# Two small tiles in front instead of one at each end, a bias computed as spare columns, and an earlier drain of t1

## The chip, the cores and the metric

The kernel runs on the 8 cores of one Trainium2 chip, one image to a core, with nothing exchanged between them. The metric is the device time of the slowest core in microseconds. Each core has a tensor engine (TensorE, PE in the rows, with its weight loads as PEld), VectorE (DVE), ScalarE (ACT), GpSimd (POOL), SyncE (SP), which here only issues transfers, and 16 DMA engines.

## The reference

For an image x of 256 channels and 80 x 80 pixels:

```python
h = (x - bn_mean) * (bn_gamma * inv) + bn_beta
X = rfft2(h); Y = X * (alpha_real + 1j * alpha_imag); h = irfft2(Y)
res2 = h
t = conv1x1(h, pi_w, pi_b)
y = gelu(dwconv3(t, dw_w, dw_b))               # 3 x 3, one filter per channel
y = conv1x1(y, fpw_w, fpw_b)
y = gelu(conv1x1(y, ffn1_w, ffn1_b))           # 512 channels
y = conv1x1(y, ffn2_w, ffn2_b)
h = conv1x1(y, po_w, po_b) + res2
out = conv1x1(h, post_w, post_b) + x
```

Everything is float32. alpha is one complex number per channel, so the Fourier part is h times its real part plus a fixed linear map along each row (an 80 x 80 matrix) times its imaginary part.

## The kernel before, in words

The image is cut along its rows into 14 tiles of 4 or 6 rows (`TILE_ROWS`, line 29), that is 320 or 480 pixels; 256 channels are two chunks of 128 partitions (KC = 2), 512 are four (KE = 4). Neighbouring 1x1 convolutions are merged on the chip at the start: w1 is fpw and ffn1, w2 is ffn2, po and post (by way of p, the product of po and post), and the biases are merged likewise, into b1 and b_out. b_out is post_b + post(po_b) + p(ffn2_b). Every float32 matrix product of the main part is three products of a high and a low half (`products`, line 325: high with high, high with low, low with high), so every operand has to be split into such halves first.

A tile t goes through these steps:

- z: the map along rows, 16 short matrix instructions on TensorE (line 354), from xw, a copy of x that has pixels on the partitions. ScalarE applies the batch norm to x (affine, line 554), VectorE adds z to it (res2, line 779). For tiles 0 and 1 it is the other way round (lines 544 and 773).
- res_h on ScalarE and res_l on VectorE (lines 565 and 788): the halves of that sum. For tiles 0 and 1 chunk by chunk, later both chunks at once.
- t1: 12 products with pi. ScalarE drains each chunk twice (take_t1): into t1_sb, the image with a border (line 580), and, scaled by the middle tap, into acc (line 582).
- the 8 other taps of the 3 x 3 filter: 16 instructions on VectorE (line 816), two chunks in turn. The last three taps need the first row of the tile that follows. Then Gelu and g1_h on ScalarE (lines 592 and 595), g1_l on VectorE (line 823).
- w1: 24 products in four chunks (f_ps), each drained by a Gelu (line 608); per two chunks g2_h on ScalarE (line 612) and g2_l on VectorE (line 830).
- post and w2: 12 and 24 products into out_ps. For tiles 0 to 11 ScalarE drains them (line 622), GpSimd's queue adds x by a transfer, and SyncE stores. For the last two VectorE adds x and bias from a loaded copy (line 841), chunk by chunk.

The order on each engine is written out by hand up to about tile 6 and is then a loop over n, in which TensorE does t1 of tile n-1, z of tile n and w1, post and w2 of tile n-4. The engines hold one another only by semaphores; an instruction that waits holds all that is behind it on its engine. Around the change the written order of TensorE (lines 482 to 518) is: t1(0), z(2) first chunk, t1(1), the merge of p, z(2) second chunk, the merge of w2 (16 instructions of line 470), z(3) first chunk, w1(0) chunks 0 to 2, z(3) second chunk, w1(0) chunk 3, the matrix instructions for b_out (line 419), t1(2), z(4), t1(3), post(0), w2(0), z(5), w1(1) chunks 0 and 1, z(6), w1(1) chunks 2 and 3, t1(4), post(1), w2(1), w1(2) and so on. A float32 matrix instruction that isn't split is two in the trace.

The loads of the start stand in SyncE's queue in this order: the raw weights of w1, xw of tile 0, pi, x of tile 0, xw of tile 1, x of tile 1, xw of tile 2, the raw weights of w2, x of tile 2.

Of the kernel before, what the change touches and what calls it, by code (L numbers as in the profile page):

```python
# [28 lines left out]
TILE_ROWS = [4] + [6] * 12 + [4]  # L29
# [60 lines left out]
def conv_block_program(nc, x, xw, vec, toep, raw_pi, raw_w1, raw_w2, out):  # L90
# [15 lines left out]
    with ctx:  # L106
# [59 lines left out]
        b_out_ps = out_ps[0][:, 0:2 * KC]  # L166
# [21 lines left out]
        b_out_made, b_out_taken = sem("b_out_made"), sem("b_out_taken")  # L188
# [134 lines left out]
        def _(pe):  # L323
# [73 lines left out]
            def post_stage(t):  # L397
                if not exists(t):
                    return
                if t == 0:  # L400
                    pe.wait_ge(post_split, 2)
                    pe.wait_ge(w2_split, 2)
                    pe.wait_ge(b_out_taken, 1)
                for c in range(KC):
# [4 lines left out]
                    mov = [[m[:, t % RES_SLOTS, k, 0:npx(t)] for m in (res_h, res_l)] for k in range(KC)]  # L409
                    products(out_ps[c][:, 0:npx(t)], [chunk(post_hl, k, c) for k in range(KC)], mov, True, False)  # L410


            def make_b_out():
                pe.wait_ge(p_copied, 1)
                pe.wait_ge(w2_split, 1)
                for o in range(KC):
# [112 lines left out]
        def _(act):  # L529
# [470 lines left out]
```

## Time and profile before

| | us |
|---|---|
| time, median of 2 runs | 259.88 (259.67 to 260.09) |
| the profiled execution | 260.01 |
| its span, slowest core | 258.2 (cores 256.8 to 258.2) |
| busy: TensorE | 252.6 |
| busy: VectorE | 221.5 |
| busy: ScalarE | 176.6 |

The span runs from the first to the last instruction of the slowest core. The difference of 1.8 us to the execution's time lies outside it. The granted clock of TensorE is 0.998 to 1.000 of full speed on all cores. A busy TensorE is not a TensorE at its peak, since its instructions overlap; what tells more here is where it is idle.

### The profile page before, as it was taken

The numbers are of one execution on the slowest core, as the hardware profiler recorded it, in microseconds if no ns is written. First come the engines' busy times: TensorE is split into PE (matmuls) and PEld (weight loads), VectorE is DVE, ScalarE is ACT, GpSimd is POOL, SyncE is SP. The second block draws the span as 40 slices with busy tenths as digits, with TensorE's granted clock in tenths as the row PEclk, the third lists the DMA queues.
The fourth block names the chain that finished last, engine by engine and source line by source line (L and its number), as shares of the span: only waits on it lengthen the run. The fifth ranks groups of instructions, "written<-read, shape, count | busy, mean of one in ns | idle before, by whom it ended". The sixth has DMA issues, their size and how long they took to land.

```text
span 258.2 us, 3630 instructions; the slowest of 8 cores (256.8 to 258.2 us)
## 1 busy us (share of the span) xinstructions
PE 252.6 (98%) x1306; PEld 221.2 (86%) x1306; DVE 221.5 (86%) x340; ACT 176.6 (68%) x261; POOL 16.1 (6%) x21
## 2 busy tenths in 40 slices
PE   7999899999999999999999999999999999999995
PEld 5788799998888888888888888888888888888895
DVE  2569999999999999999799798897996999978332
ACT  4469798869658687696585876975857585656450
POOL 1000000002100101001001001010010010101000
PEclk9999999999999999999999999999999999999999
DMA  6999554023575461651744505106033042354521
GB/s 141 267 324 307 199 159 160 7 77 48 130 152 157 68 173 73 138 174 15 150 148 75 179 0 81 75 5 148 3 57 95 3 76 77 57 143 86 146 79 51
DMA packets 14520, 29.07 MB, mean 113 GB/s; under 512 B 1167, under 2 KB 12295, under 8 KB 14375
## 3 DMA queue, kind: packets, MB, share of 16 engines
q1 hardware_dynamic: 10960, 22.97, 28.7%
q0 software_dynamic: 3264, 5.74, 14.5%
q8 instruction: 10, 0.16, 0.3%
q10 hardware_dynamic: 279, 0.14, 0.2%
q14 instruction: 7, 0.06, 0.1%
HBM read 22.29 MB, written 6.55 MB: 112 GB/s over the span
## 4 chain that ended last, share of the span: by engine, by line
PE 87%; DMA 5%; DVE 3%; ACT 1%; issue 1%; SPq 1%; DVEq 0%
PE out_ps L331 40%; PE f_ps L331 27%; PE t_ps L331 12%; PE z_ps L354 7%; DMA x_sb<-in_x 5%; DVE acc_sb L816 2%; PE out_ps L419 1%; ACT acc_sb L582 0%; ACT acc_sb L592 0%; ACT t_sb L580 0%; SPq L250 0%; SPq L280 0%; DVE g_l L823 0%; SPq L279 0%; DVE x_sb L773 0%
## 5 line engine op out<-in xcount | busy, mean ns | idle before, releaser
L816 DVE SCALAR_TENSOR_TENSOR acc_sb<-t_sb,vecs,acc_sb 128x480 f32<-128x480 f32 (+1 forms) x224 | 139.5, 686 | 0.6 <-ACT acc_sb L582 0.6
L608 ACT ACTIVATE g_sb<-f_ps,b 128x480 f32<-128x480 f32 (+1 forms) x56 | 35.7, 639 | 36.9 <-PE f_ps L331 36.8
L830 DVE TENSOR_TENSOR g_l<-g_sb,g_h 128x960 fp32r<-128x960 f32 (+1 forms) x28 | 31.0, 1108 | 17.2 <-ACT g_h L612 17.2
L331 PE MATMUL f_ps<-g_h,w_h 128*128 128x480 f32 (+1 forms) x112 | 42.3, 377 | 0.4 <-DVE g_l L823 0.4
L331 PE MATMUL f_ps<-g_h,w_l 128*128 128x480 f32 (+1 forms) x112 | 41.4, 370 | 0.0
L331 PE MATMUL out_ps<-g_l,w_h 128*128 128x480 f32 (+1 forms) x112 | 41.4, 369 | 0.0
L331 PE MATMUL out_ps<-g_h,w_l 128*128 128x480 f32 (+1 forms) x112 | 41.3, 369 | 0.0
L331 PE MATMUL f_ps<-g_l,w_h 128*128 128x480 f32 (+1 forms) x112 | 41.3, 369 | 0.0
L331 PE MATMUL out_ps<-g_h,w_h 128*128 128x480 f32 (+1 forms) x112 | 41.2, 368 | 0.0
L354 PEld LDWEIGHTS z_ps<-toep_sb,xw_sb 120*128 120x128 f32 (+1 forms) x224 | 27.1, 192 | 3.0 <-issue 1.3
L354 PE MATMUL z_ps<-toep_sb,xw_sb 120*128 120x120 f32 (+1 forms) x224 | 27.8, 276 | 1.0 <-DMA xw_sb<-in_xw 0.5
L622 ACT ACTIVATE xres_sb<-out_ps,b_out 128x480 f32<-128x480 f32 (+1 forms) x24 | 15.4, 652 | 18.2 <-PE out_ps L331 18.2
L612 ACT ACTIVATE g_h<-g_sb 128x960 fp32r<-128x960 f32 (+1 forms) x28 | 27.2, 970 | 0.9
L940 POOL DMA_DIRECT2D xres_sb<-in_x x12 | 14.6, 1214 | 184.4 <-ACT xres_sb L622 184.4
L331 PEld LDWEIGHTS f_ps<-g_h,w_h 128*128 128x128 f32 x112 | 21.1, 188 | 3.3 <-issue 0.5
L331 PEld LDWEIGHTS out_ps<-g_h,w_h 128*128 128x128 f32 x112 | 21.0, 188 | 3.1 <-issue 0.3
L331 PEld LDWEIGHTS out_ps<-g_h,w_l 128*128 128x128 f32 x112 | 21.0, 188 | 2.8
L331 PEld LDWEIGHTS f_ps<-g_l,w_h 128*128 128x128 f32 x112 | 21.0, 188 | 2.7
L331 PEld LDWEIGHTS out_ps<-g_l,w_h 128*128 128x128 f32 x112 | 21.0, 188 | 2.7
L331 PEld LDWEIGHTS f_ps<-g_h,w_l 128*128 128x128 f32 x112 | 21.0, 188 | 2.6
L580 ACT ACTIVATE t_sb<-t_ps,vecs 128x480 f32<-128x480 f32 (+1 forms) x26 | 17.0, 653 | 5.7 <-PE t_ps L331 5.6
L331 PE MATMUL out_ps<-res_h,post_l 128*128 128x480 f32 (+1 forms) x56 | 20.7, 370 | 0.0
(80 smaller groups left out, 350.5 us busy)
## 6 DMA issues: line engine op xcount, KB each, us to landing
xw_sb<-in_xw SPq DMA_DIRECT2D x12, 512.0 KB, 6.0
x_sb<-in_x SPq DMA_DIRECT2D x12, 480.0 KB, 6.7
out<-xres_sb SPq DMA_DIRECT2D x12, 480.0 KB, 2.8
xres_sb<-in_x POOLq DMA_DIRECT2D x11, 480.0 KB, 5.7
t_sb<-in_raw_w SPq DMA_DIRECT2D x1, 1024.0 KB, 14.7
xw_sb<-in_xw SPq DMA_DIRECT2D x2, 320.0 KB, 5.7
x_sb<-in_x SPq DMA_DIRECT2D x2, 320.0 KB, 6.6
g_sb<-in_raw_w SPq DMA_DIRECT2D x2, 256.0 KB, 4.1
```

The costliest lines, as they stand in the source:

```text
L331: ins = mm(dst, stat[i][a], mov[i][b], start=(first and i == 0 and p == 0), stop=(last and i == n - 1 and p == len(PASSES) - 1))
L354: last = mm(z[:, 1 - e, g * rows * HW:(g + 1) * rows * HW], xw_sb[0:rows * HW, t % XW_SLOTS, 2 * g + e, c * 128:(c + 1) * 128], toep_sb[0: ...
L419: last = mm(b_out_ps[:, 2 * o:2 * o + 1], w[:, q, o * 128:(o + 1) * 128], v(b, q), start=(i == 0 and q == 0), stop=(i == 1 and q == KC - 1))
L580: activation(t1_rows([t], k), image_rows(src), ACT.Identity, bias=v("pi_b", k)).then_inc(t1_taken, 1)
L608: activation(g2_sb[:, c, 0:npx(t)], f1_ps[c % 2][:, 0:npx(t)], ACT.Gelu, bias=b1[:, c:c + 1]).then_inc(gelu2_done, 1)
L612: activation(g2_h[:, two, 0:npx(t)], g2_sb[:, two, 0:npx(t)], ACT.Copy).then_inc(g2_h_done, 1)
L622: activation(xres_sb[:, t % 2, k, 0:npx(t)], out_ps[k][:, 0:npx(t)], ACT.Identity, bias=b_out[:, k:k + 1]).then_inc(out_taken, 1)
L816: stt(a, t1_rows(tiles, k, dh, dw), tap_w(dh, dw, k), a, ALU.mult, ALU.add) \
L830: tt(g2_l[:, two, 0:npx(t)], g2_sb[:, two, 0:npx(t)], g2_h[:, two, 0:npx(t)].bitcast(f32), ALU.subtract).then_inc(g2_l_done, 1)
L940: pool.dma_start(xres_sb[:, t % 2, :, 0:npx(t)], rows_of(x, t), accum_op=ALU.add) \
```

## The change

It has four parts.

- The tiles are of 4, 4 and then twelve times 6 rows, so tile 1 has 4 rows instead of 6 and tile 13 has 6 instead of 4. The number of tiles stays.
- po's bias goes through post with the data: tile 0 gets two spare columns that hold po_b, written as high and low half by two small instructions each on ScalarE and VectorE at the start. Post of tile 0 works on 322 columns, and ScalarE adds the result to b_out ahead of the drain of tile 0.
- ffn2's bias is a product of its own, 8 instructions in the trace, 64 columns wide, right behind the merge of w2 and into a bank of t1, in place of 16 of one column behind w1 of tile 0.
- ScalarE drains the first chunk of t1 of tile 0 ahead of res_h of tile 1, the second behind it.

```diff
-TILE_ROWS = [4] + [6] * 12 + [4]
+TILE_ROWS = [4] * 2 + [6] * 12
+BIAS_COLUMNS = 2
...
-        b_out_ps = out_ps[0][:, 0:2 * KC]
+        b_out_ps = t1_ps[0][:, 0:BIAS_WIDE * KC]
+        po_bias_ps = [ps[:, npx(0):npx(0) + 1] for ps in out_ps]
+        bias_columns = slice(npx(0), npx(0) + BIAS_COLUMNS)
...
-                    part = 128 if TILE_ROWS[t] == ROWS else TILE_ROWS[t] // GROUPS * HW
+                    part = 128 if TILE_ROWS[t] == ROWS and exists(t + 1) else TILE_ROWS[t] // GROUPS * HW
...
@@ t1_stage
+                if t == 2:
+                    pe.wait_ge(b_out_taken, 1)
@@ post_stage
-                    pe.wait_ge(b_out_taken, 1)
+                    pe.wait_ge(po_b_high, 1)
+                    pe.wait_ge(po_b_low, 1)
+                columns = npx(t) + (BIAS_COLUMNS if t == 0 else 0)
...
-                    mov = [[m[:, t % RES_SLOTS, k, 0:npx(t)] for m in (res_h, res_l)] for k in range(KC)]
-                    products(out_ps[c][:, 0:npx(t)], [chunk(post_hl, k, c) for k in range(KC)], mov, True, False)
+                    mov = [[m[:, t % RES_SLOTS, k, 0:columns] for m in (res_h, res_l)] for k in range(KC)]
+                    products(out_ps[c][:, 0:columns], [chunk(post_hl, k, c) for k in range(KC)], mov, True, False)
@@ make_b_out
-                pe.wait_ge(w2_split, 1)
+                wait_for(pe, t1_taken, 1, 2 * KC, 2)
                 for o in range(KC):
-                    for i, (w, b) in enumerate(((r_p, "ffn2_b"), (r_post, "po_b"))):
-                        for q in range(KC):
-                            last = mm(b_out_ps[:, 2 * o:2 * o + 1], w[:, q, o * 128:(o + 1) * 128], v(b, q),
-                                      start=(i == 0 and q == 0), stop=(i == 1 and q == KC - 1))
+                    for q in range(KC):
+                        last = mm(b_out_ps[:, BIAS_WIDE * o:BIAS_WIDE * (o + 1)], r_p[:, q, o * 128:(o + 1) * 128],
+                                  v("ffn2_b", q).to_broadcast([128, BIAS_WIDE]), start=(q == 0), stop=(q == KC - 1))
@@ the order of TensorE
             make_w2(1)
+            make_b_out()
             z_stage(3, 0, 1)
             w1_stage(0, 0, 3)
             z_stage(3, 1, 2)
             w1_stage(0, 3, KE)
-            make_b_out()
@@ take_out, ScalarE
+                    if t == 0:
+                        activation(b_out[:, k:k + 1], po_bias_ps[k], ACT.Identity, bias=b_out[:, k:k + 1]) \
+                            .then_inc(b_out_whole, 1)
+                        act.wait_ge(b_out_whole, k + 1)
...
+            def po_bias_high():
+                act.wait_ge(vecs_loaded, 16)
+                for k in range(KC):
+                    last = activation(res_h[:, 0, k, bias_columns], v("po_b", k).to_broadcast([128, BIAS_COLUMNS]),
+                                      ACT.Copy)
+                last.then_inc(po_b_high, 1)
@@ the order of ScalarE
             bn_root()
+            po_bias_high()
...
             affine_z(1)
+            take_t1(0, 0, 1)
             res_high(1)
-            take_t1(0)
+            take_t1(0, 1, 2)
             take_t1(1)
@@ VectorE
+            def po_bias_low():
+                dve.wait_ge(po_b_high, 1)
+                for k in range(KC):
+                    last = tt(res_l[:, 0, k, bias_columns], v("po_b", k).to_broadcast([128, BIAS_COLUMNS]),
+                              res_h[:, 0, k, bias_columns].bitcast(f32), ALU.subtract)
+                last.then_inc(po_b_low, 1)
...
             bn_program()
+            po_bias_low()
...
             split_g1(0)
+            take_b_out()
...
             res2(3)
-            take_b_out()
```

In these rows x12 and the like count instructions of the program. ScalarE in the first 20 us, before: L544 is affine_z, L565 res_h, L580 and L582 are the pair of drains of a t1 chunk.

```order
L565 ACTIVATE res_h<-x_sb 128x320 x2
L544 ACTIVATE xres_sb<-z_ps,bn 128x480 x2
L565 ACTIVATE res_h<-x_sb 128x480 x2
L580 ACTIVATE t_sb<-f_ps,vecs 128x4x80
L582 ACTIVATE acc_sb<-f_ps,bn,vecs 128x320
L580 ACTIVATE t_sb<-f_ps,vecs 128x4x80
L582 ACTIVATE acc_sb<-f_ps,bn,vecs 128x320
L580 ACTIVATE t_sb<-t_ps,vecs 128x6x80
L582 ACTIVATE acc_sb<-t_ps,bn,vecs 128x480
```

The same place in the changed kernel (L552, L573, L588 and L590 are the same four):

```order
L573 ACTIVATE res_h<-x_sb 128x320 x2
L552 ACTIVATE xres_sb<-z_ps,bn 128x320 x2
L588 ACTIVATE t_sb<-f_ps,vecs 128x4x80
L590 ACTIVATE acc_sb<-f_ps,bn,vecs 128x320
L573 ACTIVATE res_h<-x_sb 128x320 x2
L588 ACTIVATE t_sb<-f_ps,vecs 128x4x80
L590 ACTIVATE acc_sb<-f_ps,bn,vecs 128x320
L588 ACTIVATE t_sb<-t_ps,vecs 128x4x80
L590 ACTIVATE acc_sb<-t_ps,bn,vecs 128x320
L588 ACTIVATE t_sb<-t_ps,vecs 128x4x80
L590 ACTIVATE acc_sb<-t_ps,bn,vecs 128x320
```

One pair of drains now stands ahead of the second res_h, and all of tile 1 has 320 columns.

TensorE around b_out, before. L470 is the merge of w2, L354 z of tile 3, L419 the bias, and the last row begins t1 of tile 2.

```order
L470 MATMUL out_ps<-t_sb 128x256 x8
L354 MATMUL z_ps<-toep_sb,xw_sb 128x120 x4
...
L331 MATMUL f_ps<-g_h,w_l 128x320
L331 MATMUL f_ps<-g_l,w_h 128x320
L419 MATMUL out_ps<-vecs,t_sb 128x1 x8
L331 MATMUL t_ps<-res_h,pi_h 128x480
```

In the changed kernel (L478 the merge, L427 the bias, L358 z of tile 3):

```order
L478 MATMUL out_ps<-t_sb 128x256 x8
L427 MATMUL t_ps<-vecs,t_sb 128x64 x4
L358 MATMUL z_ps<-toep_sb,xw_sb 128x120 x4
L335 MATMUL f_ps<-g_h,w_h 128x320
...
L335 MATMUL f_ps<-g_h,w_l 128x320
L335 MATMUL f_ps<-g_l,w_h 128x320
L335 MATMUL t_ps<-res_h,pi_h 128x480
```

The bias has moved from between w1 of tile 0 and t1 of tile 2 to between the merge of w2 and z of tile 3.

VectorE behind the taps of tile 0, before. L801 splits w2, L788 makes res_l (of tiles 2 and 3), L816 are taps of tile 1, L779 adds z of tile 3.

```order
L788 TENSOR_TENSOR res_l<-x_sb,res_h 128x960
L801 TENSOR_TENSOR w_l<-out_ps,w_h 128x512
L816 SCALAR_TENSOR_TENSOR acc_sb<-t_sb,vecs,acc_sb 128x480 x4
L795 TENSOR_TENSOR post_l<-t_sb,post_h 128x512
L816 SCALAR_TENSOR_TENSOR acc_sb<-t_sb,vecs,acc_sb 128x480 x2
L779 SCALAR_TENSOR_TENSOR x_sb<-z_ps,bn,x_sb 128x480 x2
L761 TENSOR_TENSOR b_out<-out_ps,vecs 128x2
L816 SCALAR_TENSOR_TENSOR acc_sb<-t_sb,vecs,acc_sb 128x480 x2
L788 TENSOR_TENSOR res_l<-x_sb,res_h 128x960
L816 SCALAR_TENSOR_TENSOR acc_sb<-t_sb,vecs,acc_sb 128x480 x2
L830 TENSOR_TENSOR g_l<-g_sb,g_h 128x2x320
```

In the changed kernel (L822, L809, L837 and L800 are the same):

```order
L782 TENSOR_TENSOR b_out<-t_ps,vecs 128x2
L822 TENSOR_TENSOR w_l<-out_ps,w_h 128x512
L809 TENSOR_TENSOR res_l<-x_sb,res_h 128x960
L822 TENSOR_TENSOR w_l<-out_ps,w_h 128x512
L837 SCALAR_TENSOR_TENSOR acc_sb<-t_sb,vecs,acc_sb 128x320 x4
L816 TENSOR_TENSOR post_l<-t_sb,post_h 128x512
L837 SCALAR_TENSOR_TENSOR acc_sb<-t_sb,vecs,acc_sb 128x320 x2
L800 SCALAR_TENSOR_TENSOR x_sb<-z_ps,bn,x_sb 128x480 x2
L837 SCALAR_TENSOR_TENSOR acc_sb<-t_sb,vecs,acc_sb 128x320 x2
L809 TENSOR_TENSOR res_l<-x_sb,res_h 128x960
L837 SCALAR_TENSOR_TENSOR acc_sb<-t_sb,vecs,acc_sb 128x320 x2
```

The taps of tile 1 have 320 columns instead of 480, and the sum for b_out stands ahead of the split of w2.

## Rows read from the trace of the kernel before

**Rows 1.** The page, its first lines: busy us, share of span, instructions

```profile
span 258.2 us, 3630 instructions; the slowest of 8 cores (256.8 to 258.2 us)
...
PE 252.6 (98%) x1306; PEld 221.2 (86%) x1306; DVE 221.5 (86%) x340; ACT 176.6 (68%) x261; POOL 16.1 (6%) x21
```

**Rows 2.** Busy us by engine in stretches of the span, one stretch

```profile
29.75:255.40 225.65, 225.60 (x1168) 199.68 (x1168) 202.06 (x291) 157.57 (x230) 15.03 (x14) 1.00 0.38 92
```

**Rows 3.** The chain that ended last: start us, length us, what

```profile
34.48 1.68 PE out_ps L419 x16
...
40.66 2.64 PE t_ps L331 x12
...
48.58 1.91 PE z_ps L354 x16
...
67.94 3.90 PE f_ps L331 x18
...
233.48 5.20 PE f_ps L331 x24
238.69 7.82 PE out_ps L331 x36
246.50 3.58 PE f_ps L331 x24
250.08 5.28 PE out_ps L331 x36
```

**Rows 4.** Timeline of VectorE: start us, us, what, idle before, releaser

```profile
16.57 1.35 DVE L773 SCALAR_TENSOR_TENSOR x_sb<-x_sb,bn,xres_sb 128x480 f32<-128x480 f32 x2 [1.97 <-DMA x_sb<-in_x]
...
20.45 7.03 DVE L816 SCALAR_TENSOR_TENSOR acc_sb<-t_sb,vecs,acc_sb 128x320 f32<-128x320 f32 x15 [0.38 <-ACT acc_sb L582]
...
38.79 1.15 DVE L788 TENSOR_TENSOR res_l<-x_sb,res_h 128x960 fp32r<-128x960 f32 x1
...
49.94 1.37 DVE L779 SCALAR_TENSOR_TENSOR x_sb<-z_ps,bn,x_sb 128x480 f32<-128x480 f32 x2
...
66.10 1.16 DVE L823 TENSOR_TENSOR g_l<-acc_sb,g_h 128x960 fp32r<-128x960 f32 x1 [0.45 <-ACT g_h L595]
...
79.56 1.16 DVE L830 TENSOR_TENSOR g_l<-g_sb,g_h 128x960 fp32r<-128x960 f32 x1
```

**Rows 5.** Timeline of TensorE near 81 us

```profile
80.87 0.46 PE L331 MATMUL out_ps<-g_h,w_h 128*128 128x480 f32 x1
```

**Rows 6.** Timeline of ScalarE, 12 to 20 us

```profile
12.85 0.97 ACT L565 ACTIVATE res_h<-x_sb 128x320 fp32r<-128x320 f32 x2
...
17.32 1.23 ACT L565 ACTIVATE res_h<-x_sb 128x480 fp32r<-128x480 f32 x2 [1.06 <-DVE x_sb L773]
18.46 0.51 ACT L580 ACTIVATE t_sb<-f_ps,vecs 128x320 f32<-128x320 f32 x1
...
19.38 0.53 ACT L580 ACTIVATE t_sb<-f_ps,vecs 128x320 f32<-128x320 f32 x1
```

**Rows 7.** Timeline of TensorE (PEld loads weights), 13 to 17 us

```profile
13.42 1.86 PEld L354 LDWEIGHTS z_ps<-toep_sb,xw_sb 120*128 120x128 f32 x16 [0.18 <-DMA xw_sb<-in_xw]
...
16.05 0.31 PE L331 MATMUL f_ps<-res_l,pi_h 128*128 128x320 f32 x1
```

**Rows 8.** Groups by shape: busy us, mean ns of one

```profile
L816 DVE SCALAR_TENSOR_TENSOR acc_sb<-t_sb,vecs,acc_sb 128x480 f32<-128x480 f32 x192 | 124.4, 709 | 0.0
...
L830 DVE TENSOR_TENSOR g_l<-g_sb,g_h 128x960 fp32r<-128x960 f32 x24 | 27.7, 1156 | 13.8 <-ACT g_h L612 13.8
...
L816 DVE SCALAR_TENSOR_TENSOR acc_sb<-t_sb,vecs,acc_sb 128x320 f32<-128x320 f32 x32 | 15.1, 546 | 0.6 <-ACT acc_sb L582 0.6
...
L830 DVE TENSOR_TENSOR g_l<-g_sb,g_h 128x640 fp32r<-128x640 f32 x4 | 3.3, 820 | 3.4 <-ACT g_h L612 3.4
```

**Rows 9.** Timeline of ScalarE near 37 us

```profile
36.66 0.74 ACT L612 ACTIVATE g_h<-g_sb 128x640 fp32r<-128x640 f32 x1
```

**Rows 10.** DMA issues in the last 8 us: KB each, us to landing

```profile
out<-xres_sb SPq DMA_DIRECT2D x2, 160.0 KB, 1.8
```

More of the change, by code:

```diff
@@ L187, in conv_block_program @@
         b1_made, b1_taken = sem("b1_made"), sem("b1_taken")
-        b_out_made, b_out_taken = sem("b_out_made"), sem("b_out_taken")
+        b_out_made, b_out_taken, b_out_whole = sem("b_out_made"), sem("b_out_taken"), sem("b_out_whole")
+        po_b_high, po_b_low = sem("po_b_high"), sem("po_b_low")
         w1_copied, p_copied, w2_copied = sem("w1_copied"), sem("p_copied"), sem("w2_copied")
@@ L566, in res_high, with take_t1 @@
                                x_sb[:, t % X_SLOTS, k:k + step, 0:npx(t)], ACT.Copy).then_inc(res_h_done, 1)
-            def take_t1(t):
+            def take_t1(t, first=0, stop=KC):
                 if not exists(t):
@@ L576, in take_t1 @@
                 wait_for(act, g1_l_done, t - 4, 1, 1)
-                for k in range(KC):
+                for k in range(first, stop):
                     wait_for(act, t1_ready, t, KC, 1 + k)
@@ L837, in add_out @@
                 dve.wait_ge(xres_loaded[t % 2], 16)
+                dve.wait_ge(b_out_whole, KC)
                 for k in range(KC):
@@ L849, in take_b_out @@
             def take_b_out():
-                add_bias(b_out, b_out_ps, 2, vv("post_b"), b_out_made, 1, b_out_taken)
+                add_bias(b_out, b_out_ps, BIAS_WIDE, vv("post_b"), b_out_made, 1, b_out_taken)
+            def po_bias_low():
[4 more added lines that the diff above has]
+                last.then_inc(po_b_low, 1)
             dve.wait_ge(vecs_loaded, 16)
             bn_program()
+            po_bias_low()
             split_w1(0)
```

## The prediction

> **What bounds the kernel now.** I read the page first. The profiled execution took 260.01 us, 258.2 of them span, and the tensor engine (PE) is busy for 252.6 [rows 1]. Then the table of stretches: from 29.75 us, when w1 of tile 0 begins, to 255.40, the last product, PE is busy 225.60 of 225.65 us [rows 2]. So three things add up to the time: when PE may begin at 29.75, how much work it then has, and whether it stays fed. The chain that ended last says the same, stage after stage of PE without a gap [rows 3].
>
> The third view is VectorE's timeline (DVE), because DVE feeds PE. In the first 80 us it has no slack either. From 20.45 us, the second tap of tile 0, it runs to 66.10 with no idle time, there it waits 0.45 for g1_h of tile 2, and then it runs on [rows 4]. Its split of g2 of tile 2 (second half) starts at 79.56 and takes 1.16, so it ends at 80.72, and the product that needs it starts at 80.87 [rows 4, 5], as soon as a signal has crossed. PE's reserve there is nil. Up to that point DVE, not PE, sets the pace in the kernel before, by a hair. Later it does not: DVE's 221.5 us of work are 15.8 per tile, PE's 252.6 are 18.0 [rows 1].
>
> **The change part by part.**
>
> *Start.* The taps of tile 0 may begin in earnest when ScalarE (ACT) has drained the second chunk of t1 of tile 0. Before: DVE waits 1.97 for x of tile 1 (until 16.57), ACT then writes res_h of tile 1, and only behind it come the pairs of copies of t1 at 18.46 and 19.38, so tap 2 starts at 20.45, 1.07 after its pair [rows 4, 6]. After: the first chunk is drained ahead of res_h. PE has it at 16.05 + 0.31 = 16.36, and 0.18 sooner at best, since the weight loader waited that long for xw of tile 1, a transfer that shrinks from 512 to 320 KB [rows 7]. From 16.18: one pair 0.92 (18.46 to 19.38), two res_h of 320 columns 0.90 (the 0.97 row less the overlap of neighbours), then 1.07: tap 2 at 19.07 [rows 6]. Gain 1.38. It needs x of tile 1 only by about 16.5, when it came before, so a faster transfer adds nothing and a faster one is not needed. Bounds: 0.9 (xw no sooner, 0.3 lost in waits) and 1.9.
>
> *b_out.* The 16 one-column products took 1.68 of PE's gapless stretch [rows 3]. The 8 new ones stand behind w2's merge, where PE next waited for DVE; at the same 0.105 each they are 0.84 us, and they delay nothing that is wanted sooner than the new start of w1, because that waits for DVE. The spare columns widen 12 products of 320 columns to 322, under 0.01 each. The few copies and sums of 2 columns fall into idle time of ACT and DVE ahead of 10 us, or are 0.2 us each on ACT at the first take_out; the cover is gone only if that drain becomes urgent. I book -1.68 for PE, from 0 (no cover) to -1.68.
>
> *Tiles.* Tile 1 has 4 rows instead of 6, tile 13 has 6 instead of 4. PE's total is the same (z is 16 instructions at either size), but its place moves. Against a 6-row tile, a 4-row one is shorter by 5.20 - 3.58 = 1.62 in w1 and by 7.82 - 5.28 = 2.54 in post and w2, 60 products in all or 0.069 each [rows 3]; the 12 of t1 give an estimated 0.83. So the last tile grows by 4.99 us, and it is paid in full: after DVE's last point of contact all of PE's work is on the path.
>
> What tile 1 gives back must be read on DVE, which sets the pace there. By form, a tap costs 709 ns at 480 columns and 546 at 320, a split 1156 and 820 [rows 8]. Tile 1 saves 16 x 0.163 = 2.61 in taps, 2 x 0.336 = 0.67 in splits of g2 and 0.33 in that of g1: 3.61 us, against the 4.99 that PE has to pay at the end. This speaks against the change: a third fewer columns saves 23% of a tap, not 33%. If taps scaled with columns (709 to 473) the taps would save 3.78 and the forecast would be 1.2 us lower. The Trainium skill ("VectorE: DVE Perf Modes", on the TRN2 errata) states that operations on SBUF pay a fixed extra latency per instruction, so that small tiles pay it more often; by that rule, the trace agrees.
>
> *Where new waits come.* PE now comes to t1 of tile 3 earlier by 1.38 + 1.68 = 3.06, at 40.66 - 3.06 = 37.6 [rows 3]. res_l of tile 3 stood at 38.79 on DVE [rows 4]; DVE reaches it at 38.79 - 1.38 - 8 x 0.163 = 36.1. But it needs res_h from ACT, whose queue in front (affine of tiles 3 and 4, gelu2, g2_h at 36.66) has moved only by 1.38: g2_h is issued at 35.28, res_h begins at 35.92 and ends at 36.93 [rows 9]. DVE, with taps of tile 1 queued behind that split, idles 0.85, and PE gets t1 of tile 3 at 38.1, 0.5 late. Then z of tile 5 starts at 48.58 - 2.55 = 46.03 [rows 3], while DVE, 1.38 + 2.61 + 0.33 - 0.85 = 3.47 earlier, reaches the addition of it at 46.5 where it was 49.94. It has to wait for both halves of z (47.0 and 47.95), 0.8 in sum, with the taps of tile 2 behind it.
>
> So DVE is earlier at the split of g1 of tile 2 by 1.38 + 3.61 - 0.85 - 0.80 = 3.34 us, at 62.8 instead of 66.10. PE would come to w1 of tile 2 at 67.94 - 3.06 - 60 x 0.069 = 60.7 by its own work, at 61.8 after the 0.5 above and some 0.3 at each half of w2 of tile 1 [rows 3]. The split ends at 62.8 + 1.1, so PE starts at 64.1 and waits some 2.3 us. With PE's reserve nil at 80.87 [rows 5], PE too ends up 3.34 earlier from there on, and its tiles take longer than DVE's, so I count no later wait. Both bounds of the waits: none, and 2.4.
>
> *End.* The last sum on DVE is the tap's operation at 480 columns instead of 320, +0.16 [rows 8], and the last store is 240 KB instead of 160, which took 1.8 [rows 10]; for this I take +0.2, between nothing and 0.9 (in proportion).
>
> Sum: -3.34 + 4.99 + 0.16 + 0.2 = **+2.0 us** on 260.01, the profiled execution, which lies 0.13 above the median of 259.88. Forecast: 262.0.
>
> **The rivals.**
>
> *PE is never starved* (faster). If DVE did not bound, PE would gain 1.38 + 1.68 and pay only the 0.83 of t1, which was done ahead of 29.75 for tile 1 and is now done behind it: -2.23, and +0.36 at the end: 258.1. For it: 225.60 of 225.65 [rows 2]. Against it: DVE's own work from 20.45 to 66.10 cannot shrink by more than 3.61. Chance 0.10.
>
> *DVE bounds, but without the two waits* of 0.85 and 0.80: 260.3, no change. It needs ACT and PE to be earlier than I work out. Chance 0.22.
>
> *DVE bounds and waits as above:* 262.0. Chance 0.58.
>
> *The clock falls* (slower). PE's new gap of about 2.3 us near 62 is longer than any it has after 29.75, where the granted clock is 1.00 throughout [rows 2]. If it made the clock fall to 1.2 GHz, each us of products would cost 1 us more; from a little over 3 us of such work the time is above 265.1, 2% over before. No row here shows a fall. Chance 0.04. By the Trainium skill ("TensorE: Matmul & The Clock Gate", "What's actually happening") the array is throttled after idling and released by activity; no run here shows it.
>
> *Transfers:* xw of tile 13 has 120 partitions now, x of the last tile is 480 KB; all are issued tens of us ahead. Something there, or anything unnamed: 0.06.
>
> **How the numbers follow.** The likeliest case is 262.0. Its start (gain of 0.9 to 1.9), its waits (0 to 2.4) and its last store (0 to 0.9), one bound at a time, give 260.3 to 262.8. The start's better bound on top of the second case gives 259.8. To leave out no more than 2 in 10 the range goes a little past these: 259.4 to 262.9. A measurement tells about 2% here, 5.2 us, and hardly any case reaches that: faster 0.01, within 2% 0.95, slower 0.04.
>
> **What would show it right or wrong.** Tap 2 of tile 0 near 19.1 and w1 of tile 0 near 28.4 show the start. Idle time of DVE ahead of res_l of tile 3 (ACT's res_h) and ahead of the addition of z of tile 5 shows the two waits; none there, and the second case holds. PE waiting about 2.3 us for g1_l of tile 2, w1 of tile 2 starting near 64.1 instead of 67.94, the last product ending near 257.0. If w1 of tile 2 starts near 60.7, I was wrong that DVE binds; if the last product ends later than 257.5, a wait is missing from my list.

## The result, and the profile after

The changed kernel takes 264.9 us (median; the kernel of before 259.64 in the same comparison). The ratio of the two is 1.0188, with a 95% interval of 1.0165 to 1.0211: slower, by 2.9 us more than forecast and outside the range of 259.4 to 262.9. The profiled execution took 265.17, 1.77 of them outside its span. In a few executions the cores of one die ran at a lower clock and took over 1% longer (one of the changed kernel, 279.83); the ratios leave these out, the medians don't.

The page of the changed kernel, where [rows 1] stood before, with the row of TensorE's granted clock that the page of before does not have:

```profile
span 263.4 us, 3624 instructions; the slowest of 8 cores (260.4 to 263.4 us)
...
PE 254.2 (97%) x1298; PEld 223.1 (85%) x1298; DVE 222.1 (84%) x342; ACT 176.5 (67%) x265; POOL 16.1 (6%) x21
...
PEclk9968999999999999999999999999999999999999
```

The cores are further apart than before (256.8 to 258.2 then), and they fall into groups by their clock. Span and mean granted clock of each:

```profile
core 0: 260.4 us, clock 1.000
core 1: 260.4 us, clock 1.000
core 2: 260.8 us, clock 1.000
core 3: 262.0 us, clock 0.993
core 4: 262.2 us, clock 0.993
core 5: 261.2 us, clock 1.000
core 6: 262.1 us, clock 0.993
core 7: 263.4 us, clock 0.987
```

Cores 0, 1, 2 and 5 ran at full clock up to their last product; the slowest of those took 261.2. So the result has two parts: 258.2 to 261.2 without any loss of clock, and 2.2 more on the core that ended last.

On core 0, one of the cores at full clock ("undisturbed" below), the forecast waits are all there. Its VectorE, where [rows 4] stood: tap 1 of tile 0, res_l of tile 3, both additions of z of tile 5, the split of g1 of tile 2:

```profile
17.45 0.89 DVE L809 TENSOR_TENSOR res_l<-x_sb,res_h 128x320 fp32r<-128x320 f32 x2 [1.21 <-ACT res_h L573]
18.27 7.50 DVE L837 SCALAR_TENSOR_TENSOR acc_sb<-t_sb,vecs,acc_sb 128x320 f32<-128x320 f32 x16
...
36.61 1.16 DVE L809 TENSOR_TENSOR res_l<-x_sb,res_h 128x960 fp32r<-128x960 f32 x1 [0.83 <-ACT res_h L573]
...
47.07 0.72 DVE L800 SCALAR_TENSOR_TENSOR x_sb<-z_ps,bn,x_sb 128x480 f32<-128x480 f32 x1 [0.88 <-PE z_ps L358]
47.96 0.72 DVE L800 SCALAR_TENSOR_TENSOR x_sb<-z_ps,bn,x_sb 128x480 f32<-128x480 f32 x1 [0.18 <-PE z_ps L358]
...
62.79 1.16 DVE L844 TENSOR_TENSOR g_l<-acc_sb,g_h 128x960 fp32r<-128x960 f32 x1 [0.44 <-ACT g_h L603]
```

And TensorE of that core, the first product of w1 of tile 2:

```profile
64.05 0.46 PE L335 MATMUL f_ps<-g_h,w_h 128*128 128x480 f32 x1 [2.08 <-issue]
```

The waits are 0.83 and 0.88 + 0.18 (forecast 0.85 and 0.80), the split begins at 62.79 (62.8), w1 at 64.05 (64.1), the gap is 2.08 (2.3). The profile names no releaser for the gap ("issue"), but the split ends at 62.79 + 1.16 = 63.95, 0.10 ahead of w1. Core 0 is the earliest of the eight, though, and the forecast was made for the slowest: on core 5 the split begins at 63.67 and w1 at 64.93. On core 3 the same gap is followed by this (stretches of 2 us; behind the busy times of the five engines stand the granted clock, the DMA share and GB/s):

```profile
64.00:66.00 2.00, 1.35 (x5) 1.17 (x6) 2.00 (x4) 0.20 (x1) 1.21 (x1) 0.78 0.70 225
66.00:68.00 2.00, 2.00 (x7) 1.66 (x6) 2.00 (x4) 0.66 (x1) 0.00 (x0) 0.50 0.80 74
68.00:70.00 2.00, 2.00 (x10) 1.72 (x9) 2.00 (x4) 0.88 (x2) 0.00 (x0) 0.87 0.61 101
```

A granted clock of 0.50 is the lower of the two levels, 1.2 instead of 2.4 GHz. A product of 480 columns there, on TensorE's timeline of core 3, against 0.38 at full clock:

```profile
65.58 0.60 PE L335 MATMUL f_ps<-g_h,w_h 128*128 128x480 f32 x1
```

Core 7, which ended last, lost its clock at another place: a gap of 0.81 us ahead of z of tile 1, whose xw had not come. TensorE there, and the stretches of that core:

```profile
13.79 2.78 PE L358 MATMUL z_ps<-toep_sb,xw_sb 80*128 80x80 f32 x16 [0.81 <-DMA xw_sb<-in_xw]
16.30 0.61 PE L335 MATMUL f_ps<-res_h,pi_h 128*128 128x320 f32 x1
16.71 0.47 PE L335 MATMUL f_ps<-res_h,pi_l 128*128 128x320 f32 x1
```

```profile
14.00:16.00 2.00, 2.00 (x15) 2.00 (x14) 1.59 (x6) 1.13 (x3) 0.00 (x0) 0.71 1.04 374
16.00:18.00 2.00, 2.00 (x9) 2.00 (x9) 0.70 (x2) 0.62 (x1) 0.00 (x0) 0.50 0.91 266
18.00:20.00 2.00, 2.00 (x9) 2.00 (x9) 0.23 (x1) 1.66 (x5) 0.00 (x0) 0.50 1.01 304
20.00:22.00 2.00, 2.00 (x12) 2.00 (x11) 2.00 (x6) 1.03 (x3) 0.00 (x0) 0.58 0.96 341
```

Its z takes 2.78 instead of 1.96 (core 0), and tap 1 of tile 0 begins at 20.58 instead of 18.27 to 19.14. The end of core 7's chain answers to the end of [rows 3]:

```profile
247.14 5.20 PE f_ps L335 x24
252.34 7.83 PE out_ps L335 x36
260.17 0.02 issue
260.19 0.72 DVE xres_sb L863
```

5.20 and 7.83 where 3.58 and 5.28 stood: the last tile is as much longer as forecast.

**One table for all kernels.** Three points of VectorE's timeline cut a core's time: tap 1 of tile 0, the split of g1 of tile 2, the last sum. The columns show where tap 1 begins, how long it is from there to the split, and from the split to the last sum, as the lowest and highest over the 8 cores. In the last two columns, cores that took longer with a lower clock stand apart; the first column holds all 8 cores, but for the first kernel. Kernels below the line of dots have the tiles of before; the names are explained in the next section.

| kernel | tap 1 begins | to the split | to the last sum |
|---|---|---|---|
| changed | 18.27-19.14; core 7 20.58 | 44.52-44.55; core 7 45.31 | 194.30-194.33; cores 3, 4, 6 195.43 |
| fill_mid | 17.84-20.35 | 44.53-44.57; core 4 44.81 | 194.32-194.34 |
| fill_start | 18.66-19.41 | 44.53-44.56 | 194.32-194.34; five cores 195.42-195.45 |
| fill_both | 18.80-19.63 | 44.53-44.57 | 194.32-194.34 |
| tiles_only | 17.21-19.78 | 45.78-45.79; cores 2, 3 45.91-45.92; cores 1, 4 46.39-46.45 | 194.32-194.35; cores 5, 7 195.40-195.43 |
| order | 18.36-19.32 | 45.14-45.18 | 194.30-194.34; five cores 195.44-195.45 |
| order2 | 18.63-20.70 | 43.85-43.87 | 194.32-194.33; cores 4, 6, 7 195.41-195.44 |
| order2_fill | 19.06-21.19 | 43.86-43.88 | 194.32-194.35 |
| light | 18.44-21.34 | 44.54-44.56; core 1 45.32 | 194.33-194.34; five cores 195.36-195.45 |
| light2 | 18.19-20.92 | 42.08-42.13; core 7 42.78 | 194.32-194.34 |
| ... | | | |
| before | 18.08-19.52 | 46.58-46.60 | 189.27-189.29 |
| t1_only | 18.69-19.44 | 46.11-46.13; cores 0 to 3 46.28-46.33 | 189.28-189.29 |
| bias_only | 18.07-19.26 | 46.87-46.89; core 1 47.62 | 189.27-189.30 |
| bias_t1 | 18.75-19.38 | 46.46-46.54; cores 0 to 3 46.83-46.97 | 189.26-189.31 |
| light_bt | 19.03-20.05 | 45.96-46.00; core 6 46.22 | 189.28-189.30 |
| pool_post | 19.39-21.39 | 46.40-46.69 | 189.27-189.30 |
| best | 18.72-19.76 | 45.87-45.88 | 189.28-189.32 |

The last two columns repeat to a few hundredths on nearly every undisturbed core (core 6 of light_bt and of pool_post take 0.2 longer to the split); what scatters is when the loads let tap 1 begin. So the change is -2.05 ahead of the split and +5.05 behind it, and each fall of the clock behind the gap costs 195.43 - 194.33 = 1.10.

### The profile page after: what moved, and what is told of

It is laid out like the page before. It is cut to its first block, busy times and chain, and to the rows that moved or that the text cites. A ratio compares the mean times of both kernels' runs of the same rounds, so it can differ in the third digit from the quotient of the medians.

```text
span 263.4 us, 3624 instructions; the slowest of 8 cores (260.4 to 263.4 us)
## 1 busy us (share of the span) xinstructions
PE 254.2 (97%) x1298; PEld 223.1 (85%) x1298; DVE 222.1 (84%) x342; ACT 176.5 (67%) x265; POOL 16.1 (6%) x21
## 4 chain that ended last, share of the span: by engine, by line
PE 79%; DVE 8%; DMA 4%; ACT 3%; issue 3%; SPq 1%; DVEq 0%
PE out_ps L335 36%; PE f_ps L335 24%; PE t_ps L335 10%; PE z_ps L358 8%; DVE acc_sb L837 5%; DMA xw_sb<-in_xw 4%; PE out_ps L478 1%; DVE res_l L809 1%; ACT x_sb L562 1%; DVE g_l L851 1%; DVE x_sb L800 1%; PE f_ps L468 1%; ACT g_h L620 1%; ACT g_sb L616 1%; ACT acc_sb L600 0%
## 5 line engine op out<-in xcount | busy, mean ns | idle before, releaser
L837 DVE SCALAR_TENSOR_TENSOR acc_sb<-t_sb,vecs,acc_sb 128x480 f32<-128x480 f32 (+1 forms) x224 | 139.5, 685 | 0.0
L358 PEld LDWEIGHTS z_ps<-toep_sb,xw_sb 120*128 120x128 f32 (+1 forms) x224 | 28.7, 201 | 2.2 <-DMA xw_sb<-in_xw 1.0
L358 PE MATMUL z_ps<-toep_sb,xw_sb 120*128 120x120 f32 (+1 forms) x224 | 29.3, 285 | 0.8 <-DMA xw_sb<-in_xw 0.8
L588 ACT ACTIVATE t_sb<-t_ps,vecs 128x480 f32<-128x480 f32 (+1 forms) x26 | 17.0, 653 | 7.1 <-PE t_ps L335 7.0
L335 PE MATMUL out_ps<-res_l,post_h 128*128 128x480 f32 (+2 forms) x56 | 20.7, 370 | 0.0
```

The source lines that it names most:

```text
L335: ins = mm(dst, stat[i][a], mov[i][b], start=(first and i == 0 and p == 0), stop=(last and i == n - 1 and p == len(PASSES) - 1))
L358: last = mm(z[:, 1 - e, g * rows * HW:(g + 1) * rows * HW], xw_sb[0:rows * HW, t % XW_SLOTS, 2 * g + e, c * 128:(c + 1) * 128], toep_sb[0: ...
L588: activation(t1_rows([t], k), image_rows(src), ACT.Identity, bias=v("pi_b", k)).then_inc(t1_taken, 1)
L837: stt(a, t1_rows(tiles, k, dh, dw), tap_w(dh, dw, k), a, ALU.mult, ALU.add) \
```

## The experiments

Edits are shown against the changed kernel (`A`) or the kernel of before (`B`). Times are medians, ratios are to the kernel of before beside the same runs.

### How much of the excess is a loss of clock?

*fill_mid* (`A`): TensorE has 9 products of 480 columns to do in its gap, into a free bank of t1.

```diff
             w2_stage(1)
+            fill_gap(9)
             w1_stage(2, 0, 3)
```

> The changed kernel with 9 products of 480 columns put into TensorE's 2.1 us gap ahead of w1 of tile 2; they write a bank that is free and nothing reads them. Clock theory (the gap lets the clock fall on some cores, and the slowest core makes the time): no core falls to 1.2 GHz between 60 and 80 us, cores without a fall at the start keep spans of 260.4 to 260.8, the time drops from 264.9 to 262 to 264, the rest being falls at the start. Rival theory (the 5 us are all waits for VectorE, and the clock is only a symptom): the time stays within 0.5 of 264.9. In both, w1 of tile 2 starts no sooner than before.

Measured 263.64, ratio 1.0145 (1.0103 to 1.0187). From 60 to 80 us the clock is 1.00 on all cores and no core shows the 1.10. Core 0: the products in the gap, and the stretch behind them, with 1.00 for the clock:

```profile
62.26 2.11 PE L491 MATMUL t_ps<-post_h,pi_h 128*128 128x480 f32 x9
```

```profile
64.00:66.00 2.00, 1.85 (x9) 1.33 (x8) 2.00 (x4) 0.06 (x1) 1.21 (x1) 1.00 0.86 146
```

Two cores still fell at the start (0.50 at 16 to 18 us on cores 3 and 4). In one of the four executions no core fell; it took 263.1.

*fill_start* (`A`): two products of zeros ahead of z of tile 1.

```diff
             make_b1(1)
+            keep_warm(2)
             z_stage(1)
```

> The changed kernel with two more warm-up products (0.96 us) ahead of z of tile 1, where core 7 had a gap of 0.81 us and then ran at 1.2 GHz from 14 to 22 us. If that gap caused the fall: no core falls before 30 us, the fall at 64 us stays on some cores (spans near 263.0, 0.9 later for the products), and the time is 263.5 to 264.5. If the fall at the start has another cause, cores of clock 0.987 stay and the time is 265.5 or more, by the 0.9 us that the products delay z of tile 1.

Measured 264.52, ratio 1.0182 (1.0122 to 1.0241). No fall at the start; five cores fell behind the gap, with spans of 262.2 to 262.5 against 260.8 to 261.5 for the other three. In the three further executions 3, 2 and none of the 8 cores show a clock below 1.000; the last of them took 263.28.

*fill_both* (`A`): both edits.

> Both fillers. Clock theory: all cores at 0.998 or more, spans of 261.0 to 261.8 on all of them, time near 263. Rival theory (waits for VectorE alone): about 265.5.

Measured 263.53, ratio 1.0157 (1.0104 to 1.0210); the clock is 0.998 or more on every core and the spans are 260.9 to 261.7. In all four executions the clock is 0.998 or more on every core; one of them took 265.42 all the same, by a single core of 263.6. It is shown, then, that the gaps bring the falls: filling one takes away its fall and leaves the other's. But only 0.8 us are got back by the ratios, 1.4 by the medians, of some 5, also because the products of zeros delay z of tile 1 as well (13.6 to 14.5, against 13.0 to 13.9).

### Which part of the change costs?

*tiles_only* (`B`):

```diff
-TILE_ROWS = [4] + [6] * 12 + [4]
+TILE_ROWS = [4] * 2 + [6] * 12
...
```

> The kernel before with the tiles of 4, 4 and twelve 6 rows and nothing else. VectorE theory: the tiles cost 5.0 us at the end and 0.4 in the last store, save VectorE 3.6, and bring waits of about 1.05 (res_h of tile 3) and 1.7 (z of tile 5, later than in the full change because b_out's products are still ahead of it); with 0.3 to 0.6 gained at the start the slowest core without a fall of the clock is 3.9 to 4.3 above before, and the time is 263.8 to 266. Rival: the tiles are a wash, since TensorE's total work is the same: 260 +- 0.5. If the short z of tile 1 matters for the fall of the clock at the start, some core shows it here.

Measured 265.5, ratio 1.0211 (1.0181 to 1.0242). The tiles alone carry the whole loss, and the gap ahead of w1 of tile 2 is there with them alone (2.08 to 2.09 on every core). On core 1 the gap ahead of z of tile 1 was 1.36 us, and the clock fell there:

```profile
14.25 2.67 PE L354 MATMUL z_ps<-toep_sb,xw_sb 80*128 80x80 f32 x16 [1.36 <-DMA xw_sb<-in_xw]
```

*t1_only* (`B`): t1 of tile 0 taken in two parts, nothing else.

```diff
             affine_z(1)
+            take_t1(0, 0, 1)
             res_high(1)
-            take_t1(0)
+            take_t1(0, 1, 2)
```

> The kernel before with the first chunk of t1 of tile 0 drained ahead of res_h of tile 1, nothing else. VectorE theory: tap 2 of tile 0 starts 0.4 to 0.9 sooner and all of it reaches the end, since VectorE sets the pace up to 81 us: 258.9 to 259.4. Rival, the start is hidden by TensorE: 259.7 +- 0.2.

Measured 259.82, ratio 0.9999 (0.9984 to 1.0013): no gain, where 0.5 to 1 us was expected. VectorE of core 1 shows where it went:

```profile
18.05 1.23 DVE L789 TENSOR_TENSOR res_l<-x_sb,res_h 128x480 fp32r<-128x480 f32 x2 [1.01 <-ACT res_h L565]
...
19.20 1.01 DVE L817 SCALAR_TENSOR_TENSOR acc_sb<-t_sb,vecs,acc_sb 128x320 f32<-128x320 f32 x2
```

The first pair of drains now stands ahead of res_h of tile 1 and delays it, and on VectorE res_l of tile 1 stands ahead of the taps. So tap 1 comes later than before (19.01 in the mean over the cores, 18.76 before), tap 2 follows it after 0.47 instead of 0.93, and only 0.2 is left.

*bias_only* and *bias_t1*: the bias part of the change alone, and with the t1 part, in both cases with the tiles of before (`A` with its lines on the tiles taken back).

> The kernel before with both bias changes, nothing else. TensorE has 1.68 us less to do between w1 of tile 0 and t1 of tile 2. VectorE theory: nearly nothing of it reaches the end, since g1_l of tile 2 and g2_l of tile 2 come no sooner: 259.4 to 260.0, with a gap on TensorE of about 1.1 ahead of w1 of tile 2. Rival, TensorE sets the pace throughout: 258.0.

> The whole change without its tiles. VectorE theory: like the earlier drain alone, 258.7 to 259.4, and no core falls at the start, where z of tile 1 has its 120 columns. If the tiles are harmless and the other parts cost the time, it is 263 or more.

Measured 260.18, ratio 1.0023 (1.0005 to 1.0040), and 260.27, ratio 1.0026 (1.0012 to 1.0040). TensorE's shorter work gains nothing, and the 2 extra instructions of ScalarE, one ahead of each drain of tile 0, cost. They stand in the queue ahead of g1_h of tile 2, for which VectorE waits 0.8 on all cores where it was 0.45 [rows 4]. ScalarE and VectorE of core 5 of bias_t1:

```profile
58.52 0.24 ACT L631 ACTIVATE b_out<-out_ps,b_out 128x1 f32<-128x1 f32 x1
...
59.22 0.25 ACT L631 ACTIVATE b_out<-out_ps,b_out 128x1 f32<-128x1 f32 x1
```

```profile
65.83 1.16 DVE L844 TENSOR_TENSOR g_l<-acc_sb,g_h 128x960 fp32r<-128x960 f32 x1 [0.80 <-ACT g_h L603]
```

### What sets the start of w1 of tile 2, and so the gap?

*light* (`A`): the first six taps of tile 1 work on one image row instead of four, so most of that filter is left out; VectorE is relieved ahead of z of tile 5.

```diff
-                        stt(a, t1_rows(tiles, k, dh, dw), tap_w(dh, dw, k), a, ALU.mult, ALU.add) \
+                        b = t1_rows(tiles, k, dh, dw)
+                        if unit == 1 and i < 6:
+                            a, b = a[:, 0:1], b[:, 0:1]
+                        stt(a, b, tap_w(dh, dw, k), a, ALU.mult, ALU.add) \
```

> The changed kernel; the first six taps of tile 1's filter work on one image row only, so most of that filter is left out and VectorE is relieved by about 4 us between 30 and 44 us; TensorE and ScalarE do all they did. Theory (VectorE sets when w1 of tile 2 may begin, and the 2.08 us gap ahead of it is what lets the clock fall): w1 of tile 2 begins near 61.8 instead of 64.1 on an undisturbed core, the gap is under 0.6, the granted clock is 1.00 from 60 to 80 us on all cores, and the time is 261.0 to 262.0. Rival (ScalarE or TensorE's own queue sets that start): it stays at 63.5 or later, the clock still falls on some cores, 264 to 265.

Measured 265.51, ratio 1.0196 (1.0155 to 1.0237). My theory fell: VectorE did some 3 us less (12 taps by 0.25: four in a row take 0.93 instead of 1.93), and the way from tap 1 to the split is 44.54 to 44.56, as without the relief. VectorE waits for it instead (core 5):

```profile
36.80 1.16 DVE L809 TENSOR_TENSOR res_l<-x_sb,res_h 128x960 fp32r<-128x960 f32 x1 [2.71 <-ACT res_h L573]
...
47.27 0.72 DVE L800 SCALAR_TENSOR_TENSOR x_sb<-z_ps,bn,x_sb 128x480 f32<-128x480 f32 x1 [1.24 <-PE z_ps L358]
```

What binds at 37 us is ScalarE's queue: res_h of tile 3 stands behind the batch norms of tiles 3 and 4. Then t1 of tile 3, post and w2 of tile 0 and z of tile 5 follow on TensorE, and VectorE takes over behind z of tile 5.

*light_bt*: the same relief (here tile 1 has 6 rows) in bias_t1.

> The tiles of before with the bias part and the t1 part of the change, and the same relief of VectorE (the first six taps of tile 1's filter on one image row only, most of that filter left out; here tile 1 has 6 rows). Theory (the 1.68 us of TensorE that the bias part saves gain nothing only because VectorE sets the pace up to about 66 us): now they come through, and the time is 258.2 to 258.9 against 260.27 without the relief. Rival (TensorE's start or its transfers set the time, VectorE does not): 260.0 to 260.4.

Measured 259.95, ratio 0.9985 (0.9965 to 1.0005): of the 1.4 to 2.1 us expected, 0.5 (46.46 to 45.97 in the table; by the ratios 1.1, with intervals of 0.4 and 0.5 to either side). Here too res_l of tile 3 waits 2.71 for res_h. So "never starved" was out of reach for a lighter VectorE, in either kernel.

*order* and *order2* (`A`): ScalarE does the batch norm of tile 4 later, in *order* as shown, ahead of the drains of t1 of tile 2; in *order2* `affine(4)` stands one line further down, behind `take_t1(2)`.

```diff
             affine(3)
-            affine(4)
             gelu2(0, 1)
             res_high(3)
+            affine(4)
             take_t1(2)
```

> The changed kernel with ScalarE's affine of tile 4 moved behind res_h of tile 3, so that VectorE no longer waits 0.83 us for res_h of tile 3. If VectorE's chain from the taps of tile 0 to g1_l of tile 2 sets the pace there, w1 of tile 2 starts 0.6 to 0.8 sooner and cores without a fall of the clock end at 259.6 to 260.0 instead of 260.4; TensorE's gap ahead of w1 of tile 2 shrinks to about 1.8. If the wait was covered, the spans stay at 260.4. The time is 263 to 265 as the clock falls or not.

> The changed kernel with ScalarE's batch norm of tile 4 behind the drains of t1 of tile 2, so that neither res_h of tile 3 nor those drains wait for it. Theory (the wait of 0.83 ahead of res_l of tile 3 is a matter of ScalarE's order and can be had back): that wait falls under 0.2, t1 of tile 3 begins near 37.5 instead of 38.1, w1 of tile 2 near 63.3 instead of 64.1, 263.9 to 264.3. Rival (what is gained there is waited for at z of tile 5): w1 of tile 2 stays within 0.3 of 64.1, 264.6 to 265.2.

Measured 265.21, ratio 1.0203 (1.0151 to 1.0255), and 263.80, ratio 1.0140 (1.0101 to 1.0178). In order the wait ahead of res_l fell to 0.15, but t1 of tile 3 then waited 1.34 for the drains of t1 of tile 2, and the way to the split grew by 0.62. In order2 both are gone, and it is 0.67 shorter than in the changed kernel; VectorE of core 0:

```profile
36.30 1.16 DVE L809 TENSOR_TENSOR res_l<-x_sb,res_h 128x960 fp32r<-128x960 f32 x1
...
46.76 0.72 DVE L800 SCALAR_TENSOR_TENSOR x_sb<-z_ps,bn,x_sb 128x480 f32<-128x480 f32 x1 [0.68 <-PE z_ps L358]
```

*light2* (`A`): the relief in tile 2, behind z of tile 5 (`unit == 2` in the edit of light; most of that filter is left out), and ScalarE's `affine(7)` behind `gelu1(2)`.

> The changed kernel; the first six taps of tile 2's filter (not tile 1's) work on one image row only, so most of that filter is left out, and ScalarE's batch norm of tile 7 stands behind its Gelu of tile 2, which would otherwise wait for it. Theory (w1 of tile 2 waits for the work of VectorE that lies behind z of tile 5, some 15 us of taps, additions and splits that a smaller tile 1 does not shorten; relief ahead of z of tile 5 is given back there in waits): w1 of tile 2 begins near 61.9 instead of 64.1 on an undisturbed core, the gap ahead of it is under 0.9, the granted clock is 1.00 from 60 to 80 us, 261.3 to 262.5. Rival (some other wait of TensorE sets it): it stays above 63, 264 or more.

Measured 262.82, ratio 1.0071 (1.0046 to 1.0096). w1 of tile 2 on core 0:

```profile
61.95 0.46 PE L335 MATMUL f_ps<-g_h,w_h 128*128 128x480 f32 x1 [0.56 <-issue]
```

The start moved to 61.95 (61.9 expected), the gap to 0.56, and no core's clock fell behind it; undisturbed spans are 257.9 to 259.2. The median is above the 261.3 to 262.5 expected, since two cores still fell at the start (spans 260.3 and 261.2). So it is the work of VectorE behind z of tile 5 that a smaller tile 1 doesn't shorten, while TensorE's work beside it got shorter. ScalarE is close behind here too: the relief is worth some 5 us (12 taps by 0.42), w1 begins 2.1 sooner, and VectorE of core 0 now waits 2.17 for g1_h of tile 2, where it waited 0.44 in the changed kernel:

```profile
60.69 1.16 DVE L847 TENSOR_TENSOR g_l<-acc_sb,g_h 128x960 fp32r<-128x960 f32 x1 [2.17 <-ACT g_h L603]
```

ScalarE is not idle between 54.1 and that wait's end, so what is left of the gap is its queue's. The move of affine(7) was made together with the relief; what each gave alone was not run.

*order2_fill* (`A`): the edits of order2 and fill_both.

> The changed kernel with the batch norm of tile 4 behind the drains of t1 of tile 2, 2 products of zeros ahead of z of tile 1 and 9 products into a free bank in the gap ahead of w1 of tile 2. Theory (the two causes add up: 1.1 from the order, 1.4 from the clock): 262.3 to 263.2, clock 1.00 on all cores, slowest span 260.0 to 261.0. Rival (the clock's part is in the order's already): 263.5 or more.

Measured 264.71, ratio 1.0144 (1.0111 to 1.0177): a miss. Both mechanisms are in place on every core (43.86 to 43.88, 194.32 to 194.35, clock 0.999 or more), but tap 1 begins at 19.06 to 21.19: on core 4, the slowest, already z of tile 0 was 2 us late, on raw weights that came late. Whether the sum of the two is 2.5 us in the median stays open.

### Can the kernel of before be had faster?

*pool_post*: bias_t1, and the low half of post is made on GpSimd.

```diff
@@ VectorE
-            split_post()
@@ GpSimd, behind its wait for b_out_made
...
+            nc.gpsimd.tensor_tensor(post_hl[1][:, :, :], r_post, post_hl[0][:, :, :].bitcast(f32), ALU.subtract)
...
```

> The tiles of before with the bias and t1 parts, and the low half of post (VectorE, 0.68 us at 33 us) made on GpSimd instead, which is idle there. Theory (VectorE sets the pace there): VectorE is 0.6 earlier from there on, 259.6 to 259.8 against 260.27 for the same kernel without it. Rival (the next wait, on ScalarE's g1_h of tile 2, takes the gain, or GpSimd's instruction slows VectorE's beside it): 260.1 to 260.5.

Measured 260.56, ratio 1.0009 (0.9989 to 1.0030): the way to the split is unchanged (46.46). Here it isn't a wait that takes most of the 0.6 back. Beside GpSimd's instruction VectorE's res_l of tile 2 takes 1.53 (1.50 on core 2), where bias_t1 has 1.15 on all cores; a wait of 0.15 for res_h of tile 3 comes on top. Core 5, GpSimd and VectorE:

```profile
29.26 1.08 POOL L966 TENSOR_TENSOR post_l<-t_sb,post_h 128x512 fp32r<-128x512 f32 x1 [27.61 <-PE t_ps L427]
```

```profile
29.83 1.53 DVE L809 TENSOR_TENSOR res_l<-x_sb,res_h 128x960 fp32r<-128x960 f32 x1
```

This is the second half of the rival in the expectation. VectorE's instruction before it (0.68, from 29.23) overlaps with GpSimd's too and is no longer than in bias_t1. That GpSimd's instruction is the cause is argued from this overlap, which best shows on all its cores too; no run tests it alone.

*best*: pool_post, with `affine(4)` as in order2 and `affine(7)` behind `gelu1(2)`.

> The tiles of before with the bias and t1 parts, the low half of post on GpSimd, and two moves of ScalarE's batch norms: tile 4 behind the drains of t1 of tile 2, tile 7 behind Gelu of tile 2. Theory (VectorE and ScalarE set the pace up to 66 us and each of these waits is on the path): w1 to w2 of tile 2 about 0.8 earlier than with the bias and t1 parts alone, 259.2 to 259.6, at or a little under before. Rival (the wait moves on again): 260.2 or more.

Measured 260.15, ratio 0.9969 (0.9949 to 0.9989), 0.3% faster than before and some 2% faster than the changed kernel by the two ratios. VectorE's wait for g1_h of tile 2 is 0.46 again, and the way to the split is 45.88, 0.71 shorter than before. The median is above the 259.2 to 259.6 expected; before took 260.54 in this comparison. Part of the ratio may be the clock's: in 6 of the 23 executions of before beside it a core shows 0.993 or less, in none of the 12 of best, and without those 6 the median of before is 260.32. Whether the edits or chance spared best the falls stays open.

## Why the prediction was wrong

**Right.** *Tiles* at the end: +4.99 paid in full; from the split to the last sum it is 194.33 - 189.28 = +5.05. The tail, +0.36: span less last sum is 3.2 on core 5 against 2.8. *b_out*: hidden, as forecast; its price on ScalarE, called a matter of cover, was real (0.3, in bias_only). The two new waits and the gap came at their places. That the split at 62.79 and w1 at 64.05 on core 0 are the forecast times to 0.1 is luck in part: that core's tap 2 begins at 18.74, 0.3 ahead of the 19.07 forecast, which makes up for longer waits. *Taps*: four of tile 1 in a row take 1.93 us at 320 columns where they took 2.59 at 480, 0.165 less each (forecast 0.163), not a third. By the Trainium skill ("VectorE: DVE Perf Modes", on the TRN2 errata) an operation on SBUF pays a fixed extra latency per instruction; by that rule, the traces agree.

**The start, "Gain 1.38", was mis-sized.** The sum was made on one core, the slowest, whose x of tile 1 had come late (the 1.97 in [rows 4]). Over the cores, tap 2 of before begins at 19.00 to 20.45; after, 0.48 behind tap 1, at 18.75 to 19.62 without core 7. Slowest against slowest that is 0.83, in the mean about 0.5. The step also left out that res_l of tile 1 stands ahead of the taps on VectorE; t1_only showed that. And it let z of tile 1 begin 0.18 sooner for its smaller xw: it begins at 13.0 to 13.9 over the cores, before at 12.7 to 14.0, and without a fall of the clock tap 1 follows that start by 5.21 to 5.28. Missing: 0.55.

**VectorE, "3.61 us, less 0.85, less 0.80":** from tap 2 to the split it is 44.05 on core 5 against 45.65 on core 1 of before, a gain of 1.60 instead of 1.96. The waits add up to 1.89 instead of 1.65. And the reason given was wrong in one point: the waits aren't subtracted from VectorE's savings, they are what is left when ScalarE and TensorE set the pace from 37 to 47 us. Light took a further 3 us from VectorE and changed nothing.

Together: -0.83 - 1.60 + 5.05 + 0.4 = +3.0 us, the 261.2 - 258.2 of the undisturbed cores, where +2.0 was forecast. By these two steps alone the time would be 263.0, just past the range; the last product then ends at 257.96 on core 5, past the 257.5 that the prediction named as a sign.

**The clock, "Chance 0.04", was the step that failed.** The gap was forecast to 0.2 us and its fall named as a rival, but as one event on one core that had to cost over 3 us. It is more like one draw on each of 8 cores at 1.10 us, and the time is that of the slowest core. It came on 3 of 8 cores in the changed kernel, and in fill_start, order and light on 5 of 8. And there was a second place which the prediction did not see, ahead of z of tile 1: with a fall there tap 1 came 1.8 later than in the mean of the other cores. The spans put the clock at 263.4 - 261.2 = 2.2 for this execution; the median lies 1.9 above the 263.0 that 261.2 would give, and the two executions without any fall, of fill_mid and fill_start, took 263.1 and 263.28. By the Trainium skill ("TensorE: Matmul & The Clock Gate", "What's actually happening") idling throttles the array and activity releases it. By that rule, the traces agree in part: 1.00 on every core where the gap was filled, 0.50 behind it on some, and 1.00 on others in spite of the same gap.

The chances were wrong where they leaned on "no row here shows a fall": [rows 2] shows no gap of 2 us either, so it was no evidence against. The size forecast for a fall left a hole too: one of 1.1 us on top of 262.0 is past the range and short of the 265.1 of the rival.

## What to carry to other kernels

Where the time is that of the slowest of several cores, read a stage's start on all of them before costing a gain, and give an event that can strike each core the chance that it strikes one. An engine that is busy without a break need not set the pace: put its work aside in thought and look for what it would wait for next; here ScalarE's queue stood close behind it, and the 3 us taken from VectorE came back as waits. Where work is moved to an idle engine, compare the durations of the instructions beside it as well as the waits (1.53 for 1.15 here). A gap opened on TensorE can cost more than the wait, here 1.1 us of clock on some cores, so a tile that shrinks on TensorE must shrink the work that it waits for too.

## What the runs showed of the hardware

- The same gap of 2.08 to 2.10 us ahead of w1 of tile 2 was followed by a granted clock of 0.50 on some cores and not on others of the same execution (cores 3 and 5 of the changed kernel); where it came, it cost 1.10 us each time, within 0.03 (in light once 1.03).
- With a tile 1 of 4 rows, gaps of 0.58 to 1.39 us ahead of z of tile 1 were followed by 0.50 (fill_mid core 4, core 7 of the changed kernel, light core 1), though gaps of 0.65 and 0.66 were not (order2 core 7, order core 5); with 6 rows a gap of 0.99 was not (bias_t1 core 0) nor one of 1.04 (pool_post core 0). Why, no run tells. The tiles of before are not free of falls either: in 8 of 76 executions of before beside the experiments, and in one of the 10 of bias_t1, one core, once two, shows 0.993 or less and a span of 259.2 to 260.0. These left no trace, so where they fell stays open.
- In t1_only, bias_only, bias_t1 the granted clock of all cores of one die was 0.81 for 3.5 to 4.7 us between 26 and 33 us, on core 0 of bias_only with TensorE busy throughout; the other die had 1.00. In bias_only the way to the split was the same on both dies but for one core (47.62 against 46.87 to 46.89), in t1_only it was 0.15 to 0.22 longer on the slower die, in bias_t1 0.3 to 0.5.

```profile
28.00:30.00 2.00, 2.00 (x15) 2.00 (x14) 2.00 (x5) 1.47 (x3) 0.00 (x0) 0.81 0.30 115
```
- GpSimd took 1.08 us for the low half of post (128 x 512), VectorE 0.68; and VectorE's res_l of 960 columns took 1.50 to 1.53 beside it instead of 1.15, on every core of pool_post and best.
- A tap on VectorE took 0.295, 0.547 and 0.711 us in the mean at 80, 320 and 480 columns (light, core 5). From these three, an estimate: 0.21 us fixed and 1.04 ns a column.
